# Six key tiles of five attention passes, and half of each state-space output product, computed from rounded pieces

## Chip, core and metric

One Trainium2 chip, one core. The metric is the device time of one execution in microseconds (us). The core has TensorE (PE, matrix products), VectorE (DVE), ScalarE (ACT), GpSimd (POOL), SyncE (SP), which starts the transfers, and DMA queues. Each engine takes its instructions in program order; semaphores hold them back where data of another engine are needed.

## What is computed

Two layers over one sequence of 128 tokens with 512 channels, all in float32. Layer 0 is cross attention (32 heads, 4 key heads) over 2048 context rows and the 128 tokens, then an attention with compressed keys, then a mixture of three experts. Layer 1 is cross attention (32 heads, 8 key heads) over 2048 context rows, then a state-space block, then a linear layer of signs. The parts that the change touches:

```python
# cross attention, both layers
q = latents @ Wq;  k = hidden @ Wk;  v = hidden @ Wv
attn = softmax(q k^T / sqrt(128))
x = x + (attn @ v) @ Wo
# state-space block, end: 8192 channels in 16 blocks of 512
g = y * silu(gate)                       # gated output, normalised per group of 1024
x = x + (g * rsqrt(mean(g^2) + 1e-5) * norm_w) @ out_proj_w.T
```

## The kernel before, in words

**Two ways to multiply.** A plain float32 product of a 128x128 by a 128x512 tile is one matmul instruction (two rows in the trace). The other way, `three_passes` (L512), splits both factors: `hi` is the value rounded to the type F32R by a copy on ACT, `lo` the rest, taken by a subtraction on DVE or POOL. Three matmuls, hi by hi, hi by lo and lo by hi, then stand for the product.

**Attention.** `attention_plan` writes one list of steps for a whole layer; every engine walks the list and issues the steps that are its own, so the list sets the order on each engine. There are eight passes g = 0 to 7, each for four heads (512 columns), over 17 key tiles of 128 in layer 0 and 16 in layer 1. Pass g takes exponentials and products with the values for its own heads, while it already makes the scores of pass h = g+1, in iterations i. Of iteration i: `S h k` is the score product of key tile k (three passes, PE, k = i-3 in the passes of this text), `KEEP` its copy to memory (ACT, L904), `MAX` the running maximum (DVE, L1028); `S` of tile k+2 writes the bank that `MAX` of tile k has read. `SUB` and `EXP g i` (ACT, L909) make the weights, `SUM` adds them up on POOL (L1103), `PV g k` is the product with the values (PE, plain in most passes, L812). In layer 0, pass 3, and in layer 1, passes 1, 3 and 5 (`ROUNDED`), PV goes by three passes instead: `HI` rounds the weights on ACT (L917) and `LO` takes the rest on POOL (L1108), and PV of a tile comes two iterations after its LO. Passes 0, 2 and 4 of layer 1 also split the values for the rounded pass after them, four tiles at a time: `VHI` on ACT (L924) and `VLO` on POOL (L1114) at i = 2, 5, 8 and 11. `K 1`, `K 2`, `K 3` are products for new keys (12 matmuls each), ahead of i = 4, 8 and 12. At the end of a pass stand `QA` (16 rows of matmuls for new queries, where another pass follows) and `SUMT`, which turns the finished sum (L823).

**State-space block.** Iteration i of 17 handles block i. On PE: `turn_out(i-1)` (L1710), `conv_proj` (L1663), `mix_heads` (L1700), `out_proj(i-1)` (L1720: four plain products with the output weights `s_w`), `heads_turned(i+1)` (L1674), `gate_proj(i+1)` (L1685 to L1690, three passes, of which the last four matmuls wait for `gate_lo`). On ACT, at the end of an iteration, `decays`; then `gate_tanh`, `outputs_turned` (L1846), `split_gate` (L1857). On POOL `split_gate` (L1948, four subtractions) and `skip` (L1911). Weights of 1 MB come into eight slots by DMA.

## Time and profile before

| | us |
|---|---|
| median of three runs (1174.98 to 1179.31) | 1177.65 |
| profiled execution, its own time | 1179.72 |
| span of the profiled execution | 1177.9 |
| PE busy | 1142.3 (97%) |
| DVE, ACT, POOL busy | 748.1, 646.8, 551.0 |

Times in the trace count from the start of the span. The busy time of an engine is a union of its instructions; matmuls overlap at their ends, so what one of them costs is read from start to start.

### The profile page before, as it was taken

The numbers are of one execution on the slowest core, as the hardware profiler recorded it, in microseconds if no ns is written. First come the engines' busy times: TensorE is split into PE (matmuls) and PEld (weight loads), VectorE is DVE, ScalarE is ACT, GpSimd is POOL, SyncE is SP. The second block draws the span as 40 slices with busy tenths as digits, with TensorE's granted clock in tenths as the row PEclk, the third lists the DMA queues.
The fourth block names the chain that finished last, engine by engine and source line by source line (L and its number), as shares of the span: only waits on it lengthen the run. The fifth ranks groups of instructions, "written<-read, shape, count | busy, mean of one in ns | idle before, by whom it ended". The sixth has DMA issues, their size and how long they took to land.

```text
span 1177.9 us, 17410 instructions
## 1 busy us (share of the span) xinstructions
PE 1142.3 (97%) x5975; PEld 859.1 (73%) x5975; DVE 748.1 (64%) x1371; ACT 646.8 (55%) x1305; POOL 551.0 (47%) x453
## 2 busy tenths in 40 slices
PE   8999999999999898999999999999999989999998
PEld 6966768976664466796788689778965587877875
DVE  5376695457677583447645764575466587887784
ACT  5355564545555373236544645455444478887872
POOL 0054765745556200005673757367645445565561
PEclk9999999999999999999999999999999999999999
DMA  8012032022014763201202120212018297888820
GB/s 298 1 37 72 9 99 72 1 72 63 19 36 150 272 229 118 72 10 55 72 10 63 39 79 10 72 30 70 10 36 293 72 326 270 294 315 281 306 90 10
DMA packets 73328, 130.52 MB, mean 111 GB/s; under 512 B 6279, under 2 KB 17034, under 8 KB 72986
## 3 DMA queue, kind: packets, MB, share of 16 engines
q1 hardware_dynamic: 73242, 129.41, 32.7%
q8 instruction: 49, 0.80, 0.3%
q14 instruction: 37, 0.30, 0.1%
HBM read 129.07 MB, written 0.33 MB: 110 GB/s over the span
## 4 chain that ended last, share of the span: by engine, by line
PE 89%; DVE 5%; ACT 3%; issue 2%; DMA 1%; SPq 0%; POOL 0%; POOLq 0%; DVEq 0%; ACTq 0%
PE banks L812 14%; PE banks L516 14%; PE banks L517 14%; PE banks L518 14%; PE banks L1663 5%; PE banks L834 5%; PE banks L727 5%; PE banks L1720 4%; PE banks L1700 2%; PE banks L1685 1%; PE banks L1686 1%; PE banks L1690 1%; PE banks L1460 1%; PE banks L1477 1%; DVE s_conv L1989 1%
## 5 line engine op out<-in xcount | busy, mean ns | idle before, releaser
L1103 POOL TENSOR_TENSOR total<-total,scores 128x512 f32<-128x512 f32 x239 | 311.3, 1303 | 62.7 <-ACT scores L909 47.2
L1028 DVE TENSOR_TENSOR top<-top,banks 128x512 f32<-128x512 f32 x248 | 170.3, 687 | 212.9 <-ACT scores L904 210.2
L904 ACT ACTIVATE scores<-banks 128x512 f32<-128x512 f32 x264 | 157.2, 595 | 223.1 <-PE banks L518 216.2
L812 PE MATMUL banks<-scores,values 128*128 128x512 f32 x398 | 198.8, 593 | 2.5 <-ACT scores L909 2.5
L909 ACT ACTIVATE scores<-scores 128x512 f32<-128x512 f32 x264 | 165.2, 629 | 56.9 <-DVE scores L1044 54.0
L1044 DVE TENSOR_TENSOR scores<-scores,banks 128x512 f32<-128x512 f32 x264 | 176.2, 679 | 1.5 <-PE banks L786 1.5
L516 PE MATMUL banks<-q_hi,k_hi 128*128 128x512 f32 x264 | 156.9, 594 | 1.9 <-DVE q_lo L938 1.2
L1100 POOL COPY total<-scores 128x512 f32<-128x512 f32 x16 | 9.8, 612 | 236.4 <-ACT scores L909 236.4
L1948 POOL TENSOR_TENSOR gate_lo<-s_w,gate_hi 128x512 fp32r<-128x512 f32 x64 | 93.4, 1492 | 51.1 <-ACT gate_hi L1857 51.1
L516 PE MATMUL banks<-wv_hi,ctx_hi 128*128 128x256 f32 x392 | 112.6, 287 | 1.2 <-DVE wv_lo L938 1.2
L518 PE MATMUL banks<-wv_hi,ctx_lo 128*128 128x256 f32 x392 | 110.9, 283 | 0.0
L517 PE MATMUL banks<-wv_lo,ctx_hi 128*128 128x256 f32 x392 | 110.9, 283 | 0.0
L517 PE MATMUL banks<-q_lo,k_hi 128*128 128x512 f32 x264 | 104.1, 394 | 0.0
L812 PEld LDWEIGHTS banks<-scores,values 128*128 128x128 f32 x398 | 74.8, 189 | 39.3 <-issue 14.3
L518 PE MATMUL banks<-q_hi,k_lo 128*128 128x512 f32 x264 | 103.4, 392 | 0.0
L516 PE MATMUL banks<-ctx_hi,wk_hi 128*128 128x512 f32 (+1 forms) x208 | 93.5, 449 | 1.1 <-DVE ctx_lo L559 1.1
L516 PEld LDWEIGHTS banks<-q_hi,k_hi 128*128 128x128 f32 x264 | 49.9, 189 | 46.4 <-issue 30.7
L518 PE MATMUL banks<-ctx_hi,wk_lo 128*128 128x512 f32 (+1 forms) x208 | 79.6, 383 | 0.0
L517 PE MATMUL banks<-ctx_lo,wk_hi 128*128 128x512 f32 (+1 forms) x208 | 79.4, 382 | 0.0
L516 PEld LDWEIGHTS banks<-wv_hi,ctx_hi 128*128 128x128 f32 x392 | 74.9, 191 | 4.3 <-DVE wv_lo L938 1.6
L517 PEld LDWEIGHTS banks<-wv_lo,ctx_hi 128*128 128x128 f32 x392 | 75.0, 191 | 2.7 <-issue 1.0
L1663 PE MATMUL banks<-xlnT,s_w 128*128 128x128 f32 x640 | 75.8, 278 | 0.3 <-ACT xlnT L496 0.3
(302 smaller groups left out, 2185.4 us busy)
## 6 DMA issues: line engine op xcount, KB each, us to landing
s_w<-s_in SPq DMA_DIRECT2D x36, 1024.0 KB, 6.8
ring<-Wq SPq DMA_DIRECT2D x64, 256.0 KB, 4.3
ring<-Wo SPq DMA_DIRECT2D x64, 256.0 KB, 2.8
s_w<-s_out SPq DMA_DIRECT2D x16, 1024.0 KB, 5.7
m_wo<-m_wo SPq DMA_DIRECT2D x8, 1024.0 KB, 7.5
s_acum<-acum_rows SPq DMA_DIRECT2D x16, 512.0 KB, 6.6
e_w<-e_w SPq DMA_DIRECT2D x6, 1024.0 KB, 11.2
ring<-Wk SPq DMA_DIRECT2D x12, 256.0 KB, 3.9
```

The lines of the kernel that those rows point to most:

```text
L516: pe.matmul(dst, w_hi, m_hi, start=start and n == 0, stop=False)
L517: pe.matmul(dst, w_hi, m_lo, start=False, stop=False)
L518: mm = pe.matmul(dst, w_lo, m_hi, start=False, stop=stop and n == len(pairs) - 1)
L727: mm = pe.matmul(dst[:, h * P:(h + 1) * P], w[c][:, h * P:(h + 1) * P], xlnT[:, c, :], start=(c == 0), stop=(c == 3))
L812: pe.matmul(banks[:, OUT_BANKS[g % 2], :], values[:, tile, kv * P:(kv + 1) * P], scores[:, u % SLOTS, :], start=(tile == 0), stop=(tile == ...
L904: nc.scalar.activation(scores[:, u % SLOTS, :], banks[:, u % SCORE_BANKS, :], ACT.Copy).then_inc(self.sem("s_kept"), 1)
L909: nc.scalar.activation(s, s, ACT.Exp).then_inc(self.sem("exps"), 1)
L1028: ins = nc.vector.tensor_tensor(top[:], top[:], s, ALU.max)
L1044: nc.vector.tensor_tensor(s, s, banks[:, MAX_BANK, :], ALU.add).then_inc(self.sem("subs"), 1)
L1103: ins = nc.gpsimd.tensor_tensor(total[:], total[:], s, ALU.add)
L1663: mm = pe.matmul(banks[:, conv_bank(m), t * P:(t + 1) * P], w[:, c, t * P:(t + 1) * P], xlnT[:, c, :], start=(c == 0), stop=(c == 3))
L1948: ins = nc.gpsimd.tensor_tensor(gate_lo[:, c, :], s_w[:, n % NSLOT, c, :], gate_hi[:, c, :].bitcast(F32), ALU.subtract)
```

## The change

Two things are done, each by three passes instead of a plain product. (1) In layer 0, pass 5, and in layer 1, passes 0, 2, 4 and 6 (`MIXED`), PV of the key tiles 3, 5, 7, 9, 11 and 13 goes by three passes: 30 products. Their weights get a HI and a LO step; the values of these tiles are split by new steps `ZHI` (ACT) and `ZLO` (POOL) at i = 3, 6, 9 and 12, one or two tiles each; their PV moves two iterations back. (2) In each of the 16 blocks of the state-space output, tiles 2 and 3 of the four go by three passes: 32 products. `split_out` rounds half of the weights (ACT, 128x1024) and takes the rest (POOL, two of 128x512, written over the slot); ACT writes half of the turned outputs rounded, and `rests_turned` takes the rest on DVE (two of 128x128). Some buffers of the block lie at other addresses.

```diff
+        pieces = range(tiles) if rounded else MIXED_TILES if g in MIXED[layer] else ()
-            if rounded and 1 <= i <= tiles:
+            if i - 1 in pieces:
                 plan += [("HI", g, i - 1)]
...
+            if g in MIXED[layer] and i in (3, 6, 9, 12):
+                plan += [("ZHI", g, i // 3 - 1), ("ZLO", g, i // 3 - 1)]
...
-                plan += [("LO", g, i - 1)] if rounded else [("PV", g, i - 1)]
-            if rounded and 3 <= i:
+                plan += [("LO", g, i - 1)] if i - 1 in pieces else []
+            if i - 3 in pieces:
                 plan += [("PV", g, i - 3)]
+            if 1 <= i <= tiles and i - 1 not in pieces:
+                plan += [("PV", g, i - 1)]
...
 ROUNDED = ((3,), (1, 3, 5))
+MIXED = ((5,), (0, 2, 4, 6))
+MIXED_TILES = (3, 5, 7, 9, 11, 13)
...
+                    elif kind == "ZHI":
+                        g, j = e[1:]
+                        act.wait_ge(self.sem("v_out"), t.at("v_out"))
+                        if g + 1 in ROUNDED[self.layer]:
+                            act.wait_ge(self.sem("lo"), self.halves_read)
+                        act.wait_ge(self.sem("pv"), self.before.get("pv", 0) + g * self.tiles)
+                        k = self.mixed_tiles(j)
+                        nc.scalar.activation(self.mixed_hi(g)[:, k, :], values[:, k, 0:P], ACT.Copy
                                              ).then_inc(self.sem("hi"), 1)
...
+                    elif e[0] == "ZLO":
+                        g, j = e[1:]
+                        pool.wait_ge(self.sem("hi"), t.at("hi"))
+                        k = self.mixed_tiles(j)
+                        nc.gpsimd.tensor_tensor(rounded_values[:, k, 0:P], values[:, k, 0:P],
+                                                self.mixed_hi(g)[:, k, :].bitcast(F32), ALU.subtract
+                                                ).then_inc(self.sem("lo"), 1)
...
-                for t in range(4):
-                    mm = pe.matmul(banks[:, 0, :], s_gT[:, b % 2, t, :], w[:, t, :],
-                                   start=(b % 2 == 0 and t == 0), stop=(b % 2 == 1 and t == 3))
-                mm.then_inc(sem("s_used"), 1)
+                for t in range(2):
+                    pe.matmul(banks[:, 0, :], s_gT[:, b % 2, t, :], w[:, t, :],
+                              start=(b % 2 == 0 and t == 0), stop=False)
+                pe.wait_ge(*reach("out_lo", b + 1))
+                pe.wait_ge(*reach("s_gT_rest", b + 1))
+                rests = out_lo[:, s_item["O", b] % NSLOT]
+                three_passes(pe, banks[:, 0, :], [(rounded_gT[:, b % 2, t, :], gT_rest[:, b % 2, t - 2, :],
+                                                   out_hi[:, t - 2, :], rests[:, t, :]) for t in (2, 3)],
+                             start=False, stop=(b % 2 == 1)).then_inc(sem("s_used"), 1)
...
+            def split_out(b):
+
+                n = s_item["O", b]
+                act.wait_ge(*reach(f"s_w_in{n % NSLOT}", (n // NSLOT + 1) * 16))
+                if b:
+                    act.wait_ge(*reach("s_used", s_item["O", b - 1] + 1))
+                nc.scalar.activation(out_hi[:], s_w[:, n % NSLOT, 2:4, :], ACT.Copy).then_inc(sem("out_hi"), 1)
```

GpSimd, layer 1, pass 2, from the third VLO (the step at i = 8) to the end of the pass, before; `v_lo` rows are VLO, `total` rows SUM:

```order
L1114 TENSOR_TENSOR v_lo<-values,v_hi 128x512
L1103 TENSOR_TENSOR total<-total,scores 128x512 x3
L1114 TENSOR_TENSOR v_lo<-values,v_hi 128x512
L1103 TENSOR_TENSOR total<-total,scores 128x512 x6
L1100 COPY total<-scores 128x512
```

The same place now; `p_lo` rows are LO (of tiles 7, 9 and 11), `rounded_values` rows ZLO:

```order
L1172 TENSOR_TENSOR v_lo<-values,v_hi 128x512
L1154 TENSOR_TENSOR total<-total,scores 128x512
L1159 TENSOR_TENSOR p_lo<-scores,p_hi 128x512
L1166 TENSOR_TENSOR rounded_values<-values,rounded_values 128x2x128
L1154 TENSOR_TENSOR total<-total,scores 128x512 x2
L1159 TENSOR_TENSOR p_lo<-scores,ctx_hi 128x512
L1172 TENSOR_TENSOR v_lo<-values,v_hi 128x512
L1154 TENSOR_TENSOR total<-total,scores 128x512
L1166 TENSOR_TENSOR rounded_values<-values,rounded_values 128x128
L1154 TENSOR_TENSOR total<-total,scores 128x512
L1159 TENSOR_TENSOR p_lo<-scores,ctx_lo 128x512
```

LO of tile 7 has come in directly behind that VLO and the sum of tile 7; by the end of the pass (two sums, LO of tile 13 and two sums follow) GpSimd has four LO and two ZLO more than before.

TensorE, layer 1, pass 2, the same iterations i = 8 to 10, before: S of tiles 5, 6 and 7, with one plain PV (tiles 7, 8, 9) behind each:

```order
L516 MATMUL banks<-q_hi,k_hi 128x512
L517 MATMUL banks<-q_lo,k_hi 128x512
L518 MATMUL banks<-q_hi,k_lo 128x512
L812 MATMUL banks<-scores,values 128x512
L516 MATMUL banks<-q_hi,k_hi 128x512
L517 MATMUL banks<-q_lo,k_hi 128x512
L518 MATMUL banks<-q_hi,k_lo 128x512
L812 MATMUL banks<-scores,values 128x512
```

And now, from PV of tile 5 behind S of tile 5 up to PV of tile 7 (its third matmul follows):

```order
L535 MATMUL banks<-ctx_lo,rounded_values 128x512
L536 MATMUL banks<-p_lo,rounded_values 128x512
L537 MATMUL banks<-ctx_lo,rounded_values 128x512
L535 MATMUL banks<-q_hi,k_hi 128x512
L536 MATMUL banks<-q_lo,k_hi 128x512
L537 MATMUL banks<-q_hi,k_lo 128x512
L851 MATMUL banks<-scores,values 128x512
L535 MATMUL banks<-q_hi,k_hi 128x512
L536 MATMUL banks<-q_lo,k_hi 128x512
L537 MATMUL banks<-q_hi,k_lo 128x512
L535 MATMUL banks<-p_hi,rounded_values 128x512
L536 MATMUL banks<-p_lo,rounded_values 128x512
```

Between S of tile 5 and the first matmul of PV of tile 7 there are now PV of tile 5 (three matmuls), S of 6, PV of 8 and S of 7, and that PV waits for LO of tile 7.

ScalarE, the end of the state-space block (blocks 14 and 15), before; `s_sq` is the square, `s_gT` rows are `outputs_turned`:

```order
L1830 ACTIVATE s_sq,s_var<-s_g 128x512
L1837 ACTIVATE s_gate<-banks 128x512
L1846 ACTIVATE s_gT<-banks,s_nw 128x128 x4
L1830 ACTIVATE s_sq,s_var<-s_g 128x512
L1846 ACTIVATE s_gT<-banks,s_nw 128x128 x4
```

And the last five of these steps now:

```order
L1910 ACTIVATE rounded_gT<-banks,s_nw 128x128 x2
L1894 ACTIVATE s_sq,s_var<-s_g 128x512
L1930 ACTIVATE out_hi<-s_w 128x1024
L1910 ACTIVATE s_gT<-banks,s_nw 128x128 x2
L1910 ACTIVATE rounded_gT<-banks,s_nw 128x128 x2
```

`out_hi`, which waits for the product of block 14, stands ahead of the turned outputs of block 15.

## Rows read from the trace of the kernel before

**Rows 1.** The page: span, busy time, and the chain that ended last, by engine.

```profile
span 1177.9 us, 17410 instructions
PE 1142.3 (97%) x5975; PEld 859.1 (73%) x5975; DVE 748.1 (64%) x1371; ACT 646.8 (55%) x1305; POOL 551.0 (47%) x453
PE 89%; DVE 5%; ACT 3%; issue 2%; DMA 1%; SPq 0%; POOL 0%; POOLq 0%; DVEq 0%; ACTq 0%
```

**Rows 2.** Timeline of PE, layer 1, pass 2: start, length, line, tiles, count.

```profile
652.19 0.39 PE L516 MATMUL banks<-q_hi,k_hi 128*128 128x512 f32 x1
652.87 1.02 PE L812 MATMUL banks<-scores,values 128*128 128x512 f32 x2
653.73 1.02 PE L834 MATMUL banks<-ring,heads 128*128 128x512 f32 x2
...
662.01 0.39 PE L516 MATMUL banks<-q_hi,k_hi 128*128 128x512 f32 x1
...
680.30 1.95 PE L727 MATMUL banks<-xlnT,ring 128*128 128x128 f32 x16
682.08 0.60 PE L823 MATMUL banks<-const,total 128*128 128x128 f32 x4
```

**Rows 3.** Windows: layer 1, pass 2, start to start of its sum.

```profile
core 0: us, PE busy (x) PEld busy (x) DVE busy (x) ACT busy (x) POOL busy (x), PEclk, DMA share, GB/s
642.50:687.00 44.50, 44.50 (x182) 30.29 (x181) 32.00 (x50) 25.09 (x45) 25.75 (x21) 1.00 0.23 66
```

**Rows 4.** Timeline of ACT, layer 1, pass 2, i = 8 (wait and releaser in brackets).

```profile
662.89 0.60 ACT L904 ACTIVATE scores<-banks 128x512 f32<-128x512 f32 x1 [2.15 <-PE banks L518]
663.39 0.62 ACT L924 ACTIVATE v_hi<-values 128x512 fp32r<-128x512 f32 x1
```

**Rows 5.** Timeline of POOL, layer 1, pass 2, from i = 8 to the pass's end.

```profile
664.09 1.27 POOL L1114 TENSOR_TENSOR v_lo<-values,v_hi 128x512 fp32r<-128x512 f32 x1 [1.74 <-ACT v_hi L924]
665.32 4.16 POOL L1103 TENSOR_TENSOR total<-total,scores 128x512 f32<-128x512 f32 x3
669.45 1.29 POOL L1114 TENSOR_TENSOR v_lo<-values,v_hi 128x512 fp32r<-128x512 f32 x1
670.70 8.99 POOL L1103 TENSOR_TENSOR total<-total,scores 128x512 f32<-128x512 f32 x6
```

**Rows 6.** Timeline of POOL, layer 1, pass 3: an LO and the SUM behind it.

```profile
721.71 1.29 POOL L1108 TENSOR_TENSOR p_lo<-scores,ctx_hi 128x512 fp32r<-128x512 f32 x1
722.96 1.29 POOL L1103 TENSOR_TENSOR total<-total,scores 128x512 f32<-128x512 f32 x1
```

**Rows 7.** Groups of instructions: count, busy us, mean ns, idle before.

```profile
L1948 POOL TENSOR_TENSOR gate_lo<-s_w,gate_hi 128x512 fp32r<-128x512 f32 x64 | 93.4, 1492 | 51.1 <-ACT gate_hi L1857 51.1
L1857 ACT ACTIVATE gate_hi<-s_w 128x1024 fp32r<-128x1024 f32 x32 | 32.4, 1076 | 0.8 <-PE banks L1690 0.8
L917 ACT ACTIVATE p_hi<-scores 128x512 fp32r<-128x512 f32 x33 | 20.7, 626 | 0.2 <-PE banks L518 0.2
```

**Rows 8.** Waits of ACT and POOL, 1000 to 1125 us: total, times, longest.

```profile
ACT s_hs L1823 <- PE banks L1674: 23.7, 11, 2.5
POOL gate_lo L1948 <- ACT gate_hi L1857: 33.0, 10, 4.3
```

**Rows 9.** Timeline of PE and POOL at the end of the state-space block.

```profile
1141.81 3.67 PE L1720 MATMUL banks<-s_w,s_gT 128*128 128x512 f32 x8 [0.26 <-ACT s_gT L1846]
1157.35 3.67 PE L1720 MATMUL banks<-s_w,s_gT 128*128 128x512 f32 x8 [1.33 <-ACT s_gT L1846]
1142.68 5.90 POOL L1948 TENSOR_TENSOR gate_lo<-s_w,gate_hi 128x512 fp32r<-128x512 f32 x4 [2.32 <-ACT gate_hi L1857]
```

**Rows 10.** PE's waits over the whole span, and a window with low clock.

```profile
PE banks L1739 <- DVE s_cT L2000: 2.5, 1, 2.5
PE banks L1674 <- DVE s_chan L2000: 2.2, 2, 1.9
955.00:962.00 7.00, 4.47 (x29) 4.30 (x28) 6.77 (x15) 5.20 (x15) 4.04 (x3) 0.81 1.04 349
```

More of the change, by code:

```diff
@@ L244 @@
     "VLO": {"lo": 1},
+    "ZHI": {"hi": 1},
+    "ZLO": {"lo": 1},
     "PV": {"pv": 1},
@@ L414, in build @@
         s_w = place("s_w", [P, NSLOT, DC, D])
+        out_lo = place("out_lo", [P, NSLOT, DC, D], F32R, at=shared)
+        acum_base = where[0]
         s_acum = place("s_acum", [P, 3, 8, P])
@@ L582, in __init__ @@
                 self.before = before.totals() if before else {}
+                self.products = [self.unit(e) for e in self.plan if e[0] == "PV"]
+                self.rounded = [self.unit(e) for e in self.plan if e[0] == "HI"]
                 self.x_bank = {}
@@ L799, in visit @@
                         three_passes(pe, heads_of(banks[:, OUT_BANKS[g % 2], :]),
-                                     [(v_hi[:, tile, :], v_lo[:, tile, :], self.rounded_slot(u), rest)], start=(tile == 0),
+                                     [(v_pair[0][:, tile, :], v_pair[1][:, tile, :], self.rounded_slot(u), rest)], start=(tile == 0),
                                      stop=(tile == self.tiles - 1)).then_inc(self.sem("pv"), 1)
@@ L1901, in ssm_act @@
                     decays(i + 2, range(4, 8))
+                if i < N_BLOCK:
+                    split_out(i)
             act.wait_ge(*reach("f_w_in", 16))
@@ L1950, in split_gate, with split_out @@
                     ins.then_inc(sem("gate_lo"), 1)
+            def split_out(b):
+                n = s_item["O", b]
+                pool.wait_ge(*reach("out_hi", b + 1))
+                for t in range(2):
+                    ins = nc.gpsimd.tensor_tensor(out_lo[:, n % NSLOT, 2 + t, :], s_w[:, n % NSLOT, 2 + t, :],
+                                                  out_hi[:, t, :].bitcast(F32), ALU.subtract)
+                ins.then_inc(sem("out_lo"), 1)
             pool.wait_ge(*reach("s_xT_hi", 1))
@@ L1967, in ssm_pool @@
                     skip(i + 1)
+                if i < N_BLOCK:
+                    split_out(i)
         def ssm_dve(dve):
```

66 lines of the change are left out of this document (52 added, 14 removed).

## Prediction

> **What bounds the kernel now.** I read the page first: PE is busy for 1142.3 of 1177.9 us, and the chain that ended last lies on it for 89% [rows 1]. Then PE's waits: the longest single one is 2.5 us, and it lies outside the passes that the change touches [rows 10]. The window of layer 1, pass 2 shows PE busy for all of its 44.50 us and POOL for 25.75 [rows 3]. So PE sets the time, and a shorter product is worth what it saves as long as its operands are there. The views that decide are therefore the timelines of the engines that are to supply the new operands: ACT and POOL in an attention pass [rows 4 to 6], and in the state-space block [rows 7 to 9].
>
> **What a rounded product saves.** In the timeline of PE three passes go from 652.19 to 652.87, 0.68 us, and the plain product behind them to 653.73, 0.86 us [rows 2]. Each product moved saves 0.18 us: 30 in attention 5.4 us, 32 in the state-space block 5.8 us, 11.2 us together. I take this from starts, not from the lengths, which overlap.
> By the Trainium skill (FP8 and Floating Point Precision, TensorE Precision Notes) a true float32 product goes through the array four times; with the gap of N/2.4 + 2.5 ns for one pass of N columns (TensorE: Matmul & The Clock Gate, Back-to-back issue gap) four passes of 512 would be 0.86 us and three 0.65, so the 62 products would save 13.3 us. The trace agrees for the plain one and shows 0.68 for the three.
>
> **What a mixed pass adds.** ACT: six HI of 0.63 us [rows 7] and four ZHI of one or two tiles. POOL: six LO of 1.29 us [rows 5, 6] and four ZLO; a ZLO is not in the trace: between nothing and the 1.29 us of a full 128x512; by its columns (a half and a quarter of that) I take 0.65 and 0.4. That is 9.8 us on POOL. Its 18.75 idle us in pass 2 [rows 3] seem room enough. But PV of a tile now waits for its LO, which is only two iterations ahead, and LO stands in POOL's queue behind steps that wait themselves.
>
> **Pass 2 of layer 1, from S of tile 5.** Let S of tile 5 start at 0. It starts right behind K 2, so nothing behind it on ACT and POOL is done yet. PE needs S 5, PV 5, S 6 and S 7 at 0.68 and PV 8 at 0.86 until it wants PV 7: 3.6. POOL has, ahead of LO 7, VLO, and this waits for VHI, which stands behind KEEP 5. Before, S 5 started at 662.01, KEEP at 662.89, VHI at 663.39, VLO at 664.09, the next SUM at 665.32 [rows 2, 4, 5]: VLO at 2.1, SUM 7 at 3.3. A SUM behind another operation costs POOL 1.25 [rows 6], so LO 7 starts at 4.6 and is done at 5.9. **PE stands for 2.3 us.**
> From here POOL has no gap left. A SUM behind a SUM takes longer, since it waits for its own total: three and a VLO from 665.32 to 669.45 make 1.43, 1.43 and 1.26 [rows 5]. The list from LO 7 on: LO 7, ZLO (0.65), SUM 8, SUM 9 (1.43 apart), LO 9, VLO, SUM 10, ZLO (0.4), SUM 11, LO 11, with 1.25 for each other step. LO 9 ends at 10.5, LO 11 at 15.9, and with SUM 12, SUM 13 and LO 13 that one at 19.8. PE: PV 7 at 5.9, S 8, PV 10, K 3 (12 matmuls, four times 0.68), S 9, PV 9 at 11.5 (in time), S 10, PV 12, S 11, and PV 11 is wanted at 14.4: **1.5 us**. PV 13 is wanted at 15.9 + 3 x 0.68 + 0.86 = 18.8: **1.0 us**. Then PV 13, PV 15, S 14, S 15 and QA (680.30 to 682.08, 1.78) [rows 2]: SUMT at 24.5, where it was at 20.07 before. S 5 itself comes earlier: up to it PE has two plain PV less and one rounded more, 1.0 us, of which I leave 0.3 for ACT, where a HI of 0.63 stands ahead of KEEP and so delays MAX and the S that needs its bank. Net +3.8 us. The last SUM ends at 22.5, so SUMT does not wait for it.
> Pass 4 is the same list: +3.8. Pass 0 is, too, but has no product with Wo in it, so POOL comes to i = 8 a little late: +4.1, an estimate. Pass 6 of layer 1 and pass 5 of layer 0 have no VLO. LO 7 is in time there. But at i = 12 ZLO waits for ZHI, which stands behind KEEP 9, the first after K 3; SUM 11 and LO 11 queue behind it. By the same prices LO 11 ends 4.7 behind the start of S 9 where PE wants it at 3.6, and in pass 6 PV 13 misses 1.0 more; in layer 0 the small K 4 hides that, but KEEP there waits for PV of the same iteration, which delays ZHI by 0.7. With 1.1 saved, +1.1 each. **Attention: 3.8 + 3.8 + 4.1 + 1.1 + 1.1 = +13.9 us.**
>
> **State-space block.** Steady blocks: ACT gets one copy of 128x1024, 1.08 us, POOL two subtractions of 1.49 [rows 7], DVE two of 128x128 on operands in PSUM. ACT waits for PE 23.7 us in 11 times, 2.2 a block, POOL 3.3 us a block for ACT [rows 8]; both have room, and `out_lo` is wanted only behind two plain products. So each of 13 steady blocks gives 2 x 0.18 = 0.36: -4.7 us. If a copy, a subtraction or the DVE step were not hidden the first to be late would be the last four matmuls of `gate_proj`, at most by 1.08 a block.
> At the end the cover is gone, as `conv_proj` has stopped. `split_out` and the square root's step stand ahead of the last `gate_lo`, whose start at 1142.68 [rows 9] goes to about 1144.7: 2.0 late. And the last `out_hi` waits for the product of block 14 and stands, with 1.08, ahead of the last turned outputs, for which PE already waits 1.33 us [rows 9]; the last product starts 2.1 late and ends 1.7 late, its three passes counted. **Together -4.7 + 1.7 = -3.0 us.**
>
> **Sum.** +13.9 - 3.0 = +10.9 us. The profiled execution took 1179.72, 2.1 above the median of 1177.65; its span is 1.8 under its own time. I add the sum to the median: **1188.5 us**. A change of 0.5% (5.9 us) is about what can be told from none here.
>
> **Rivals.**
> *The savings come through* (12%). PE is busy wherever one looks, POOL has 18.75 idle us in a pass [rows 3], and the longest waits of PE are not on a product with rounded weights [rows 10], of which the kernel has 65 already. For this LO would have to be early enough: then -11.2 + 1.7 = -9.5, 1168 us. Against it stands that the rounded passes have the matmuls for new values in them as well, which give LO time, and no VLO. It is decided at PV 7 of pass 2: no wait there, and this holds.
> *Stalls at half the size* (14%). If POOL gets through its list faster, as where ACT reaches VHI earlier, the 19.3 us of stall in the sum (13.9 + 5.4) halve: 9.7 - 5.4 - 3.0 = +1.3, 1179 us, 1174 to 1184 with the halves uneven.
> *The clock falls* (12%). The longest wait of PE, 2.5 us, is followed by a lower grant: 0.81 as the mean of the window from 955 to 962, its low part being the level of 1.2 GHz where the rest has 2.4 [rows 10]. A stall of 2.3 us in three passes could do the same; 0.19 of 7 us is 1.3 us of clock lost each time, more if ACT and DVE are then late as well: 1192 to 1197 us. Much of it would fall into time in which PE waits for POOL anyway.
> By the Trainium skill (TensorE: Matmul & The Clock Gate, HAM oscillation) waits between bursts of matmuls make the clock gate throttle again each time, at a price of half the throttled time. The window from 955 agrees.
> *The state-space block gets slower too*: ACT or POOL as its new bound gives at most 1.08 - 0.36 = +0.7 a block, +10 us; I give it 2% and leave it out of the range.
>
> **Chances and range.** Forecast 60%, its own range 1184 to 1193. With 12% and 14% below and 14% above: faster by over 0.5% 0.12, within 0.5% 0.14, slower 0.74. The range that leaves 2 in 10 outside: from 1172, in the second rival's reach, to 1195.
>
> **What the profile of the changed kernel would show.** In layer 1, passes 0, 2 and 4: PE waits of about 2.3, 1.5 and 1.0 us before a rounded PV, released by the LO on POOL, and POOL without a gap from the VLO at i = 8 to the end; pass 2 near 48.3 us long instead of 44.5. In pass 6 and layer 0, pass 5: one or two of about 1 us. State-space blocks 0.36 us shorter each, with a late `gate_lo` and a last product about 1.7 us later at the end. It would be wrong if PV 7 does not wait, if LO takes much less than 1.29 us, or if ACT, with HI ahead of KEEP, makes S wait in every other iteration, which I have put at 0.3 us a pass.

## Result: 1.9% slower, and the profile after

The changed kernel takes 1198.33 us (median of 4 runs, 1197.06 to 1199.80) where the kernel before, run beside it, takes 1176.32 us (1171.12 to 1179.31). The ratio is 1.0187, with a 95% interval of 1.0161 to 1.0213: 22 us slower, where 10.9 us were forecast. The direction was forecast right and the size was not; 1198.3 lies above the range of 1172 to 1195. What follows is read in the two profiled executions, whose spans (1196.6 us and 1177.9 us) differ by 18.7 us.

The head of the page after, which answers to [rows 1]:

```profile
span 1196.6 us, 17815 instructions
PE 1139.4 (95%) x6037; PEld 870.3 (73%) x6037; DVE 759.3 (63%) x1403; ACT 681.0 (57%) x1371; POOL 646.0 (54%) x535
PE 75%; POOL 9%; issue 6%; DVE 5%; ACT 4%; DMA 1%; SPq 0%; POOLq 0%; ACTq 0%; DVEq 0%
```

PE is busy for 2.9 us less than before and the span is 18.7 us longer. POOL, which had no part in the chain before, now has 9% of it, and 95.0 us more work. Windows of the changed kernel, from a pass's first SUM to the next one's: layer 0, pass 5, then layer 1, passes 0, 2, 4 and (up to its end) 6; below them steady state-space blocks and the last 36 us. Columns as in [rows 3]; the granted clock is the third from the right, 1.00 being 2.4 GHz:

```profile
289.40:338.50 49.10, 47.24 (x204) 33.08 (x202) 29.50 (x49) 26.64 (x51) 30.63 (x27) 1.00 0.14 42
539.40:586.50 47.10, 42.13 (x171) 29.10 (x172) 28.75 (x43) 28.61 (x55) 35.55 (x31) 0.96 0.10 29
650.70:701.30 50.60, 46.15 (x188) 32.02 (x187) 32.09 (x50) 28.88 (x55) 35.63 (x31) 0.97 0.19 57
765.47:814.59 49.12, 44.54 (x188) 31.11 (x187) 32.19 (x50) 28.91 (x55) 35.58 (x31) 1.00 0.20 60
878.80:924.00 45.20, 41.00 (x154) 27.55 (x153) 28.01 (x46) 25.02 (x48) 29.38 (x26) 0.99 0.41 145
995.00:1160.00 165.00, 163.86 (x1051) 138.56 (x1050) 140.48 (x317) 149.51 (x341) 138.45 (x103) 1.00 0.79 273
1160.00:1196.00 36.00, 28.54 (x114) 19.57 (x112) 18.45 (x39) 11.17 (x24) 11.68 (x10) 0.86 0.02 8
```

The last 36 us of the kernel before, for comparison:

```profile
1141.70:1177.70 36.00, 30.11 (x119) 18.50 (x119) 19.19 (x42) 11.54 (x25) 8.99 (x7) 0.95 0.02 8
```

Pass 2 was 44.50 us with PE busy throughout [rows 3]; it is now 50.6, with 4.5 us in which PE is idle. Pass 4 runs the same program as pass 2 with about the same waits (4.5 us against 4.3) in 49.1; the 1.5 us between them are the clock (0.97 against 1.00). The waits that make the idle time, for the whole span (total, times, longest):

```profile
PE banks L535 <- POOL p_lo L1159: 17.6, 15, 2.2
PE banks L1779 <- ACT rounded_gT L1910: 3.0, 2, 1.9
PE banks L1748 <- POOL gate_lo L2022: 2.1, 1, 2.1
```

The first and the third were not there before; the second takes the place of the 0.26 and 1.33 us for `s_gT` in [rows 9]. Those on `p_lo` stand in pass 4 ahead of PV 7, PV 11 and PV 13, which the timeline of PE shows with the wait in brackets:

```profile
790.49 0.50 PE L535 MATMUL banks<-ctx_hi,rounded_values 128*128 128x512 f32 x1 [2.18 <-POOL p_lo L1159]
800.52 0.50 PE L535 MATMUL banks<-p_hi,rounded_values 128*128 128x512 f32 x1 [1.14 <-POOL p_lo L1159]
804.88 0.50 PE L535 MATMUL banks<-ctx_hi,rounded_values 128*128 128x512 f32 x1 [1.14 <-POOL p_lo L1159]
```

POOL in the same pass, to be held against [rows 5]. A row without a bracket started as soon as the one above it ended (at `...` rows are left out):

```profile
778.82 1.29 POOL L1172 TENSOR_TENSOR v_lo<-values,v_hi 128x512 fp32r<-128x512 f32 x1 [1.80 <-ACT v_hi L975]
780.07 1.28 POOL L1154 TENSOR_TENSOR total<-total,scores 128x512 f32<-128x512 f32 x1
781.32 0.74 POOL L1166 TENSOR_TENSOR rounded_values<-values,rounded_values 128x256 fp32r<-128x256 f32 x1
782.02 1.30 POOL L1154 TENSOR_TENSOR total<-total,scores 128x512 f32<-128x512 f32 x1
783.27 1.75 POOL L1159 TENSOR_TENSOR p_lo<-scores,p_hi 128x512 fp32r<-128x512 f32 x1
784.98 1.75 POOL L1154 TENSOR_TENSOR total<-total,scores 128x512 f32<-128x512 f32 x1
786.69 1.28 POOL L1172 TENSOR_TENSOR v_lo<-values,v_hi 128x512 fp32r<-128x512 f32 x1
787.94 1.27 POOL L1154 TENSOR_TENSOR total<-total,scores 128x512 f32<-128x512 f32 x1
789.18 1.26 POOL L1159 TENSOR_TENSOR p_lo<-scores,ctx_hi 128x512 fp32r<-128x512 f32 x1
...
814.59 0.61 POOL L1151 COPY total<-scores 128x512 f32<-128x512 f32 x1 [7.10 <-ACT scores L948]
```

The VHI that this VLO at 786.69 needs, on ACT:

```profile
785.68 0.62 ACT L975 ACTIVATE v_hi<-values 128x512 fp32r<-128x512 f32 x1
```

The reader is to see three things. LO 7 (789.18) ends when PV 7 starts. POOL has no gap from the VLO of iteration 5 at 778.82 until its last SUM of this pass: the VLO of iteration 8, at 786.69, comes 0.39 us after its VHI is done (786.30), so it is POOL that is late, though not by much. And between its last SUM and the first of the next pass POOL stands for 7.1 us, since that SUM needs weights that do not exist yet; behind passes 0, 2 and 4 it was under 7.0 us in none of the runs. Of POOL's 18.75 idle us in [rows 3] these 7 were not to be had. (Pass 2 has one gap in the list, 1.44 us ahead of the ZLO at i = 12, whose ZHI waits on ACT behind a KEEP.)

The end of the state-space block, PE: the waits for the turned outputs of block 13, for the last `gate_lo` and for the last turned outputs, where [rows 9] had 0.26 us, nothing and 1.33 us. Above and below the wait for `gate_lo`, the same `mix_heads` step in block 13 and in block 15:

```profile
1144.77 1.90 PE L1758 MATMUL banks<-s_xch,s_mix 128*128 128x64 f32 x16
...
1156.37 1.95 PE L1779 MATMUL banks<-s_w,s_gT 128*128 128x512 f32 x4 [1.14 <-ACT rounded_gT L1910]
...
1164.71 0.83 PE L1748 MATMUL banks<-gate_lo,xT_hi 128*128 128x512 f32 x2 [2.07 <-POOL gate_lo L2022]
...
1166.18 3.52 PE L1758 MATMUL banks<-s_xch,s_mix 128*128 128x64 f32 x16
...
1176.41 1.96 PE L1779 MATMUL banks<-s_w,s_gT 128*128 128x512 f32 x4 [1.89 <-ACT rounded_gT L1910]
```

### The profile page after: what moved, and what is told of

Same layout as the page of the kernel before. It is cut to its first block, busy times and chain, and to the rows that moved or that the text cites. A ratio compares the mean times of both kernels' runs of the same rounds, so it can differ in the third digit from the quotient of the medians.

```text
span 1196.6 us, 17815 instructions
## 1 busy us (share of the span) xinstructions
PE 1139.4 (95%) x6037; PEld 870.3 (73%) x6037; DVE 759.3 (63%) x1403; ACT 681.0 (57%) x1371; POOL 646.0 (54%) x535
## 4 chain that ended last, share of the span: by engine, by line
PE 75%; POOL 9%; issue 6%; DVE 5%; ACT 4%; DMA 1%; SPq 0%; POOLq 0%; ACTq 0%; DVEq 0%
PE banks L535 12%; PE banks L536 12%; PE banks L537 12%; PE banks L851 9%; POOL total L1154 5%; PE banks L1721 5%; PE banks L764 4%; PE banks L873 4%; PE banks L1779 2%; PE banks L1758 2%; POOL p_lo L1159 1%; PE banks L1748 1%; PE banks L1744 1%; PE banks L1743 1%; PE banks L1518 1%
## 5 line engine op out<-in xcount | busy, mean ns | idle before, releaser
L851 PE MATMUL banks<-scores,values 128*128 128x512 f32 x338 | 169.9, 599 | 2.5 <-ACT scores L948 2.5
L535 PE MATMUL banks<-q_hi,k_hi 128*128 128x512 f32 x264 | 147.6, 559 | 2.4 <-DVE q_lo L989 1.2
L851 PEld LDWEIGHTS banks<-scores,values 128*128 128x128 f32 x338 | 63.9, 191 | 36.9 <-issue 14.1
```

Source lines behind the costliest of these rows:

```text
L535: pe.matmul(dst, w_hi, m_hi, start=start and n == 0, stop=False)
L851: pe.matmul(banks[:, OUT_BANKS[g % 2], :], values[:, tile, kv * P:(kv + 1) * P], scores[:, u % SLOTS, :], start=(tile == 0), stop=(tile == ...
```

## Where the 18.7 us of span come from

By the starts of POOL's first SUM of each pass, and in the state-space block by ACT's copies of a block's states, before and after:

| stretch | forecast | measured |
|---|---|---|
| layer 0, pass 5 | +1.1 | +2.0 |
| layer 1, pass 0 | +4.1 | +6.9 |
| pass 2 | +3.8 | +6.1 |
| pass 4 | +3.8 | +4.7 |
| pass 6 | +1.1 | +2.3 |
| **attention** | **+13.9** | **+21.9** |
| up to the first turned output | 0 | -3.2 |
| 13 steady blocks | -4.7 | -4.3 |
| end | +1.7 | +5.1 |

(The difference to 18.7 is what the other stretches moved, some tenths each.) The -3.2 is no gain of the change: the profiled execution of before had two stretches of low clock there, one of them in [rows 10], and that of after had none. It is also why the spans differ by less than the 22 us of the medians: 1179.72 us, the profiled time of before, lies 3.4 us above its median.

## The experiments

Each ratio below is against the kernel before on the same chip. The theory, once the traces had been compared: PE waits because POOL's list is too long from iteration 5 on, with LO 7 behind a VLO as its worst place, and the low clock after the longest waits adds to it. Rivals: ACT, where HI and ZHI stand ahead of KEEP, delays S; the two parts disturb each other; or only the place of VLO matters.

### The two parts apart

`MIXED = ((), ())` leaves out the mixed passes; a bound on the output blocks that are rounded leaves out the other part (`...` marks lines left out, here and in the cuts below):

```diff
+ROUNDED_OUT = 0        # 16, 13 or 14 in the other kernels
...
-                if i < N_BLOCK:
+                if i < ROUNDED_OUT:
                     split_out(i)
```

> The attention part of the change alone; the state-space block is that of the kernel before. Theory (the loss is made in the five mixed attention passes): by the starts of the first SUM of each stage the changed kernel lost 2.0 us in layer 0, pass 5, then 6.9, 6.1, 4.7 and 2.3 us in passes 0, 2, 4 and 6 of layer 1, 21.9 in all, so this kernel is 20 to 23 us slower than the one before (ratio 1.017 to 1.020), as slow as the changed kernel or a little slower, with the same waits of PE on LO: three of 2.35, 1.15 and 1.3 us in each of passes 0, 2 and 4. Rival (part of the loss comes from how the two parts share memory, semaphores or the clock): then it is under 17 us slower.

Measured: 1.0173 (1.0155 to 1.0190), 1197.3 us against 1178.0, and the same stage lengths as the changed kernel (pass 4 49.11, pass 2 50.60), the same 17.6 us of waits on `p_lo`. The attention part makes the loss, within the intervals.

> The state-space part alone, all 16 output blocks in rounded pieces, no mixed pass. Theory: 13 steady blocks give 0.335 us each, 4.4 us, and the last blocks cost 5.1 us, so the time is that of the kernel before within 2 us (ratio 0.998 to 1.002), with the last turned output leaving POOL about 18 us ahead of the end as before plus 5. Rival (the 3.2 us that the changed kernel gained between the last attention pass and the first turned output belongs to this part and is no accident of the clock): then it is 3 us or more faster.

Measured: 1.0012 (0.9990 to 1.0034). The blocks of the steady part are 12.09 us long, before 12.42, so 0.33 us each; from ACT's copy of block 14's states to the end it takes 46.3 us, before 41.2. Gain and loss cancel. The 3.2 us ahead of the first output are in its profiled run as in the changed kernel: no low clock there. In the profiled run with 14 blocks the low clock is back in that part, so it belongs to a run and not to the change.

> State-space part alone, and only in output blocks 0 to 12; blocks 13 to 15 take the plain product as in the kernel before. No mixed pass. Theory (the gain is made in the steady blocks, the loss in the last ones, where no convolution product is left to hide the copies and subtractions): 13 blocks at 0.335 us give 4.4 us and the tail costs nothing, so the time is 3 to 5 us under that of the kernel before (ratio 0.996 to 0.9975). Rival (the tail is late for another reason, as the pieces of memory that moved): it stays within 2 us of the kernel before.

> State-space part alone with rounded products in blocks 0 to 13. Theory (two separate causes of the 5 us at the end: split_out of block 13 stands on POOL ahead of the last gate_lo; the last out_hi stands on ACT ahead of the last turned outputs): only the first is left, so PE waits 2.2 us for gate_lo and not for rounded_gT, and the time is 2 to 3 us above that with 13 blocks and as much under that with 16. Rival (the tail loses for the last block alone): as fast as with 13 blocks.

> The kernel with rounded output products in blocks 0 to 12 and no mixed pass once more, on the same chip as the two kernels beside it. Theory: 0.992 to 0.996 of the kernel before, as measured. Rival (the first result was a lucky draw of the clock): 0.997 or more.

| rounded output blocks | ratio | interval |
|---|---|---|
| 16 | 1.0012 | 0.9990 to 1.0034 |
| 14 | 1.0015 | 0.9999 to 1.0032 |
| 13 | 0.9940 | 0.9920 to 0.9959 |
| 13, again | 0.9957 | 0.9939 to 0.9976 |

13 blocks are faster than both kernels, and than the one before by 5 to 7 us by these ratios, where 4.4 were worked out. PE's waits from 1130 us on, first with 14 blocks, then from 1120 us on with 13:

```profile
PE banks L1749 <- POOL gate_lo L2030: 2.1, 1, 2.1
PE banks L1782 <- ACT s_gT L1918: 1.3, 1, 1.3
PE banks L1787 <- ACT rounded_gT L1918: 1.1, 1, 1.1
```

```profile
PE banks L1782 <- ACT s_gT L1918: 1.5, 2, 1.3
```

The wait for `gate_lo` is there with 14 blocks and gone with 13, as forecast: `split_out(13)` is the one that stands ahead of it on POOL. That of 1.89 us for the last outputs is back at the 1.3 us of before with 14. The 1.1 us for the outputs of block 13, which the forecast did not have, is gone with 13 blocks as well. The rival, that the last block alone loses, is out. But 14 blocks cost as much as 16 and not 2 to 3 us less, so that half of the forecast failed: the profile of 14 blocks has 47.5 us from block 14's states to the end, that of 13 has 39.7, and the clock there is lower with 14. The ends of the runs with 14 and with 13 blocks, the granted clock in the third column from the right:

```profile
1140.00:1178.50 38.50, 30.93 (x114) 19.94 (x112) 17.11 (x36) 9.39 (x22) 7.52 (x6) 0.80 0.02 7
```

```profile
1130.00:1166.50 36.50, 30.31 (x135) 18.64 (x134) 20.98 (x49) 13.38 (x31) 9.54 (x8) 0.99 0.02 8
```

With the waits of 1.1 and 2.1 us there is 0.80 of the clock, without them 0.99. The waits themselves are some 3 of the 7.8 us between 47.5 and 39.7; the low clock is the likely cause of the rest. This rests on one profiled run of each; over all runs the mean clock was 0.986 to 0.995 with 14 blocks and 0.990 to 0.998 with 13.

### The order on POOL

```diff
-                plan += [("VHI", h, i // 3), ("VLO", h, i // 3)]
+                plan += [("VHI", h, i // 3)]
...
                 plan += [("LO", g, i - 1)] if i - 1 in pieces else []
+            if values_split:
+                plan += [("VLO", h, i // 3)]
```

> Attention part alone, with one step moved on POOL: the VLO of an iteration stands behind its SUM and LO and not ahead of them. All operations are the same. Theory (LO 7 is late because it queues behind a VLO that itself waits for VHI on ACT): the wait of 2.35 us ahead of PV 7 is gone in passes 0, 2 and 4, with the clock that it costs in passes 0 and 2; the later two waits of each pass, which come from POOL's backlog and from ZLO, shrink but stay. The kernel is 8 to 14 us slower than the one before, against 20 to 23 for the attention part as changed. Rival (ACT, where HI stands ahead of KEEP, or the amount of work on POOL makes the loss): the order on POOL matters little and it stays 17 us or more slower.

Measured: 1.0189 (1.0174 to 1.0204). As an account of the loss by the place of VLO alone the theory fell: the wait ahead of PV 7 did shrink from 2.18 to 1.16 us, about the length of one VLO less, but that ahead of PV 11 grew from 1.14 to 2.59 us, and pass 4 took 50.4 us.

> Attention part alone, with both kinds of weight step moved on POOL: VLO and ZLO stand behind the SUM and LO of their iteration. All operations are the same and as many. Theory (order on POOL alone): POOL has 18.75 idle us a pass for 9.8 us of new work, so no PV waits for its LO, each of the 30 rounded products gives its 0.18 us, and the kernel is 3 to 6 us faster than the one before. Rival (total work on POOL, backlog): waits of 1 us or more stay ahead of PV 11 and PV 13 and it is 3 us or more slower. Rival (ACT delays S, since HI stands ahead of KEEP): PE's waits on MAX or on the banks of the scores grow, and it is 2 us or more slower with no waits on LO.

Measured: 1.0089 (1.0062 to 1.0117), half the loss, where a gain was forecast. In pass 4 both rivals show: PE waits 0.89 us ahead of PV 11 for LO, and 0.91 us ahead of an S for MAX. Pass 4, and two rows of ACT in it:

```profile
759.62:807.12 47.50, 44.99 (x188) 30.95 (x187) 32.68 (x50) 28.86 (x55) 35.21 (x31) 1.00 0.20 62
```

```profile
783.45 0.42 ACT L977 ACTIVATE rounded_values<-values 128x256 fp32r<-128x256 f32 x1 [1.39 <-issue]
790.38 0.31 ACT L977 ACTIVATE rounded_values<-values 128x128 fp32r<-128x128 f32 x1 [0.73 <-POOL v_lo L1181]
```

These are ZHI. In passes 0, 2 and 4 it writes over the second head's values, which VLO reads (`act.wait_ge(self.sem("lo"), self.halves_read)`), so ACT waits for POOL, with EXP and KEEP behind it in its queue (the 1.39 us end when POOL's VLO does, though the row names no releaser). The prediction has no price for this wait. With VLO put later ACT is held up, and a part of the wait has moved to S.

```diff
-            if (h in ROUNDED[1] if layer else g == 1) and i % 3 == 2 and i // 3 < chunks:
+            if h in ROUNDED[1] and i % 3 == 1 and i // 3 < chunks if layer else g == 1 and i % 3 == 2 and i // 3 < chunks:
```

> Attention part alone in the order of the changed kernel, with one thing moved: VHI and VLO of layer 1 stand in iterations 1, 4, 7 and 10, one earlier than in the changed kernel. Total work is the same, and no VLO stands ahead of LO 7 in its iteration. Theory (the wait at PV 7 comes from the VLO ahead of LO 7, those at PV 11 and PV 13 from POOL's load): the wait of 2.35 us ahead of PV 7 falls to under 1 us, and the two later ones stay at about 1.2 us each; 10 to 15 us above the kernel before. Rival (all of it is load, the place is nothing): PV 7 waits as before and it is 18 us or more above.

Measured: 1.0185 (1.0169 to 1.0200), as much as the rival gave. In pass 4 the wait ahead of PV 7 fell only from 2.18 to 1.64 us and one of 1.92 us came ahead of PV 3, where now a VLO stood in front of LO 3. (In pass 2 the wait at PV 3 was followed by a low clock, and PV 7, reached later by it, did not wait.) A single step's place explains neither the size nor the sum of the waits.

### How much POOL has to do

Now work is taken away and the order kept. The SUM of the mixed passes leaves out three of the four heads, and each LO is made to wait for the SUM ahead of it:

```diff
-                            ins = nc.gpsimd.tensor_tensor(total[:], total[:], s, ALU.add)
+                            w = P if e[1] in MIXED[self.layer] else 512
+                            ins = nc.gpsimd.tensor_tensor(total[:, 0:w], total[:, 0:w], s[:, 0:w], ALU.add)
...
+                        if e[1] in MIXED[self.layer]:
+                            pool.wait_ge(self.sem("sums"), t.at("sums"))
```

> Attention part alone, in the order of the changed kernel, with the SUM steps of the five mixed passes on POOL over 128 of 512 columns (the other three heads of the running total are left out), and every LO of them waiting for the SUM before it. POOL keeps each step and its place, but loses about 0.9 us at each of 15 SUMs a pass; what ACT, DVE and PE do is unchanged. Theory (PE's waits come from POOL's list: its total work behind iteration 8, and at PV 7 the place of LO 7 behind a VLO that waits for VHI): the waits of 1.15 and 1.3 us ahead of PV 11 and PV 13 are gone, that ahead of PV 7 shrinks from 2.35 to about 1.4 us, the clock does not fall any more, and the time is within 4 us of the kernel before, against 20 for the attention part as changed. Rival (ACT, with HI and ZHI ahead of KEEP, makes S late, and POOL only follows): it stays 10 us or more slower.

Measured: 1.0054 (1.0030 to 1.0077), about 6 us above before, where the bound was 4 and the attention part as changed has 20. Pass 4 and its waits:

```profile
756.39:802.36 45.97, 44.02 (x188) 31.27 (x187) 31.58 (x50) 28.86 (x55) 22.99 (x31) 1.00 0.21 63
PE banks L536 <- POOL p_lo L1163: 1.8, 2, 1.5
```

POOL went from 35.6 to 23.0 us, the pass from 49.1 to 46.0, and ACT, with its order and work untouched, made PE wait nowhere in the pass: the ACT rival is out for this order. The clock did not fall in any mixed pass. What is left is a wait of 1.5 us ahead of PV 7, as forecast for the place of VLO, and one of 0.4.

```diff
-                plan += [("LO", g, i - 1)] if i - 1 in pieces else []
+                plan += [("LO" if rounded else "DLO", g, i - 1)] if i - 1 in pieces else []
```

> Attention part alone, with the 30 LO of the mixed passes on DVE instead of POOL, each behind the MAX of its iteration; it overwrites the weights in place, so it waits for POOL's SUM of the same tile. POOL's work falls by 1.29 us for each, DVE's grows by about 0.7. Theory (POOL's list is the bound behind iteration 8): the waits ahead of PV 11 and PV 13 are gone; SUM 7 is still behind VLO, so LO 7 ends 0.6 us earlier at most and PE waits some 1.7 us for PV 7; the time is 0 to 6 us above that of the kernel before. Rival (DVE, which now waits for POOL with SUB and MAX queued behind the LO, carries the delay to S and EXP): waits of PE on MAX or EXP take the place of those on LO, and it is 10 us or more slower.

Measured: 1.0330 (1.0300 to 1.0360), 38 us slower: the theory's number was far off, and what the rival named is seen, DVE passing the delay on. Over the whole span, PE's waits:

```profile
PE banks L537 <- DVE top L1087: 15.2, 22, 0.9
PE banks L537 <- DVE p_lo L997: 9.4, 8, 2.0
```

The DVE step takes 0.69 us but first waits up to 1.88 us for POOL's SUM, with SUB and MAX of the next tiles queued behind. Work was moved off POOL, and the wait on POOL's list came along.

```diff
-            if g in MIXED[layer] and i in (3, 6, 9, 12):
+            if g in MIXED[layer] and i in (3, 6):
...
-MIXED_TILES = (3, 5, 7, 9, 11, 13)
+MIXED_TILES = (3, 5, 7)
```

> Attention part alone with tiles 3, 5 and 7 rounded in the five mixed passes, not 3, 5, 7, 9, 11 and 13: 15 products in place of 30, which save 2.7 us. Theory (each late LO has its own cause): the wait of 2.35 us ahead of PV 7 stays in passes 0, 2 and 4, together with the clock that it costs in one or two of them, and those ahead of PV 11 and PV 13 are gone: 3 times 2.35 less 2.7 makes 4 to 8 us above the kernel before. Rival (POOL has in the later tiles what it is short of, and a wait at PV 7 would otherwise hide what follows): then the time falls to that of the kernel before or under it, or stays above 12.

Measured: 1.0107 (1.0083 to 1.0130), 12 us slower, above the 4 to 8 and at the edge of the rival: PV 7 waits 2.2 us in all three passes as before and nothing waits later, but in the profiled run the clock now falls in all three, and not in one or two. Pass 4, and 2 us of it right behind the start of PV 7, where the clock is at its half level of 1.2 GHz:

```profile
758.50:807.40 48.90, 46.58 (x185) 31.46 (x184) 32.02 (x50) 26.92 (x50) 30.69 (x25) 0.97 0.19 59
784.00:786.00 2.00, 2.00 (x6) 1.10 (x4) 0.00 (x0) 0.00 (x0) 1.86 (x2) 0.53 0.00 0
```

### Spreading the steps

```diff
+            tiles_split = g in MIXED[layer] and i in (3, 5, 7, 9)       # (3, 5, 7, 11) in the wider one
+            if tiles_split:
+                plan += [("ZHI", g, (i - 3) // 2)]
...
+                values_split = h in ROUNDED[1] and i in (1, 3, 5, 7)    # (1, 3, 5, 9) in the wider one
...
                 plan += [("LO", g, i - 1)] if i - 1 in pieces else []
+            if values_split:
+                plan += [("VLO", h, chunk)]
+            if tiles_split:
+                plan += [("ZLO", g, (i - 3) // 2)]
```

> Attention part alone, all 30 products rounded, the same operations, but their steps spread over the pass: in layer 1 VHI and VLO stand in iterations 1, 3, 5 and 7 instead of 2, 5, 8 and 11, and ZHI and ZLO in 3, 5, 7 and 9 instead of 3, 6, 9 and 12 in all five passes; VLO and ZLO stand behind SUM and LO, and ZHI ahead of VHI, so that it waits for a VLO of two iterations before. Theory (what counts is how much POOL has to do behind iteration 8, where it runs without a gap, while it idles ahead of it): 2.6 us of VLO and 0.5 of ZLO leave that stretch and no LO stands behind a step that waits, so PE's waits on LO fall under 1 us each and the time is between 5 us under and 3 us above that of the kernel before, some 8 to 12 us under that with both steps only put behind. Rival (POOL's total of about 36 us a pass against 40 is too tight wherever it stands): waits move to earlier tiles and it stays 8 us or more above the kernel before.

Measured: 1.0079 (1.0062 to 1.0096), over the 3 us of the theory and in reach of the rival's 8, but the waits did not move to earlier tiles. One wait of 2.2 us is left in each of the three passes, ahead of PV 7, and none over 0.3 us behind it. POOL ahead of that PV 7 in pass 4, and what DVE did at the time:

```profile
778.03 1.31 POOL L1173 TENSOR_TENSOR p_lo<-scores,p_hi 128x512 fp32r<-128x512 f32 x1
779.28 1.77 POOL L1168 TENSOR_TENSOR total<-total,scores 128x512 f32<-128x512 f32 x1
781.01 1.75 POOL L1186 TENSOR_TENSOR v_lo<-values,v_hi 128x512 fp32r<-128x512 f32 x1
782.72 0.74 POOL L1180 TENSOR_TENSOR rounded_values<-values,rounded_values 128x256 fp32r<-128x256 f32 x1
```

```profile
779.06 2.55 DVE L1003 TENSOR_TENSOR wv_lo<-ring,wv_hi 128x512 fp32r<-128x512 f32 x2 [0.47 <-ACT wv_hi L916]
```

> Attention part alone, spread as before, but the last VHI and VLO of a pass in iteration 9 instead of 7, and the last ZHI and ZLO in 11 instead of 9. In the first spread version one wait was left in each of passes 0, 2 and 4: 2.3 us ahead of PV 7, with POOL's VLO of iteration 7 (1.75 us) standing between LO 5 and LO 7. Theory (a wait is there where the list of POOL between two LO is longer than PE's between the two PV): without that VLO PV 7 waits 0.6 us or not at all, the clock does not fall behind it, and the VLO meets LO 9 with time to spare; each of the three passes is 43.4 to 45 us long against 46.7 to 47.8 and the time is between 5 us under and 2 us above the kernel before. Rival (no place on POOL is free: the wait reappears ahead of PV 9 or PV 11 with 1.5 us or more): 6 us or more above the kernel before.

Measured: 1.0057 (1.0035 to 1.0079), 5.8 us slower. Pass 4 and PE's waits in it:

```profile
753.40:799.96 46.56, 44.51 (x188) 31.05 (x187) 32.93 (x50) 29.05 (x55) 35.39 (x31) 1.00 0.21 63
PE banks L547 <- POOL p_lo L1173: 1.4, 3, 0.9
```

The wait ahead of PV 7 fell to 0.9 us, as a list shorter by one VLO should make it, but the pass, at 46.56 us, is longer than the 43.4 to 45 forecast: 0.32 us stand ahead of PV 11, 0.22 ahead of PV 13 and 0.49 ahead of an S that waits for MAX. POOL is busy for 35.4 us, stands for 7.1 between two passes, and from iteration 5 on has no gap in this order either; its other idle time, 4.1 us, lies ahead of that. So the last test takes work out and leaves this order:

> Attention part alone in the order of the wider spread, with tiles 3, 5 and 7 rounded instead of six: POOL has 3.9 us of LO and 1.2 us of ZLO less in a pass, PE saves 0.5 instead of 1.1 us. Theory (with six tiles POOL is the bound of the pass: 35.4 us of work, 7.1 us from its last SUM to the next pass's first, and 4 us of early gaps make the 46.6 us): the wait ahead of PV 7, 1.07 us with a ZLO of 1.19 us in POOL's list ahead of it, is gone, as are those ahead of PV 9 to 13, and passes 2 and 4 are 43.9 to 45 us long; the kernel is within 3 us of the one before. Rival (the order itself delays S through ACT or DVE, with VHI and ZHI in early iterations): passes stay at 45.5 us or more and it is 3 to 6 us slower.

Measured: 1.0014 (1.0000 to 1.0027). Pass 4 and its waits:

```profile
751.43:796.17 44.74, 44.42 (x185) 30.69 (x184) 31.72 (x50) 26.99 (x50) 30.64 (x25) 1.00 0.22 65
PE banks L547 <- POOL p_lo L1173: 0.2, 1, 0.2
```

With 30.6 us on POOL in place of 35.4 the waits are gone but for 0.2 us, and the pass is 44.7 us, within 0.3 of the pass before, as expected by the theory and against the rival of 45.5 or more. ACT has 2.1 us less to do as well (27.0 against 29.1), so this run alone does not tell the two engines apart; the run with the shorter SUM, which changed POOL alone, does for the order of the changed kernel. Three products should have brought the pass to 43.9, so 0.8 us are lost in places that these runs do not name.

Each order was also run with 13 rounded output blocks:

> The attention part spread as in the run before, and rounded output products in blocks 0 to 12 alone. If the two parts add up, this is the time of the spread attention part less 5 to 8 us; by the theory 1163 to 1172 us, faster than both kernels. Rival (a gain in one part is given back in the other, as by the clock): no faster than 13 blocks alone, 1169 us, or slower.

> The attention part of the run before with rounded output products in blocks 0 to 12. Theory: the two parts add, so the time is that of 13 blocks alone (0.994 of the kernel before) less 0 to 5 us: ratio 0.989 to 0.995. Rival: the attention part still costs more than its 5.4 us of savings and the ratio is above 0.996.

> The kernel of the run before with rounded output products in blocks 0 to 12: the candidate for a version that beats both kernels and that with 13 blocks alone. Theory: 0.993 to 0.997, no better than 13 blocks alone by more than 2 us, since three tiles save 0.5 us a pass at most. Rival (the three tiles cost something at the boundary of a pass): 0.998 or more.

Measured: 1.0037 (1.0017 to 1.0056), 1.0042 (1.0022 to 1.0063) and 0.9956 (0.9942 to 0.9969). The forecasts of the first two, both faster than the kernel before, failed; that of the third held: it is as fast as 13 blocks alone (0.9957 and 0.9940) and no faster. The first is the sum of its measured parts (1.0079 with 0.994 to 0.996 gives 1.002 to 1.004), the second is over it (1.0057 gives 1.000 to 1.001, and 1.0042 was measured). Its profiled run has a mean clock of 0.990 where the wider spread alone had 0.997, and the stretch between the layers, where both run the same program, takes 168.4 us against 164.4. Why its clock was lower these runs do not show. **The best version is the kernel before with rounded output products in blocks 0 to 12**; no mixed pass that was tried pays.

## Why the prediction was right in direction and wrong in size

**The step that failed is what a stall costs.** The prediction added up the stalls at their bare length and put the low clock behind them at nothing in the sum; and at the end of the state-space block it let two delays overlap. The stalls themselves came out at nearly their forecast size: 19.3 us were in the sum for attention, and PE waited 17.6 us for LO, or about 20 us in the prediction's terms, from start to start, since the matmul ahead of each of the 15 waits then shows its 0.39 us and not 0.23.

- **PE sets the time; a rounded product saves 0.18 us.** Held: 13 blocks of two products each became 0.334 us shorter (forecast 0.36). In attention the same saving is buried under the waits.
- **POOL's 18.75 idle us "seem room enough".** Behind that sentence the prediction worked out waits against it, but never asked how much of the room lies where the work goes. 7.1 us lie between two passes and 4.07 between a pass's first SUM and its first VLO. By this rough count 7.6 are left for the 9.8 that were added.
- **LO 7 behind a VLO that waits for VHI: 2.3 us.** The wait came out at 2.18 (2.34 from start to start), in part by luck. POOL was not free at S 5, as the sum took it to be: it had been running without a gap for 7.9 us when it reached the VLO of iteration 8, two steps of 1.75 us among them, and was 0.39 us behind VHI. So both limits lay close together, and lifting one uncovers the other: with VLO put behind LO 7 the wait was still 1.16 us, where that run's forecast had none.
- **PV 11 1.5 us, PV 13 1.0.** Measured 1.14 and 1.14 (1.3 each from start to start). Sum of the three waits for the pass: forecast 4.8, measured 4.9.
- **Net per pass +3.8: mis-sized.** Pass 4, with no low clock, took +4.7: the 4.9 of stalls, some tenths for the first matmul behind each, which takes 0.50 us and not 0.39, and other small gaps, less 1.08 saved. Passes 0 and 2 had low clock behind their wait of 2.2 us, which cost pass 2 another 1.5 us (+6.1) and pass 0 about as much (+6.9). That is about 3 of the 8.0 us that attention lost beyond the forecast; the first matmuls are, as an estimate from pass 4, 0.1 us at each of 15 waits, 1.5 us; the rest, some 3 us, lies in small gaps and stays open. The clock was a rival of 12%, "1.3 us of clock lost each time", much of which was to fall into time in which PE waits anyway. Of that little was seen: pass 2's later waits were 0.99 and 1.15 us, against 1.14 and 1.14 in pass 4.
- **Pass 6 and layer 0, pass 5, +1.1 each.** Measured +2.3 and +2.0, with waits for LO of 2.1 and 1.8 us, of the size that the forecast had; the net is again the larger one.
- **Steady state-space blocks hidden.** Held: PE busy for 163.9 of 165 us from 995 on.
- **End +1.7: the other step that failed.** The delay of 2.0 for `gate_lo` and that of 2.1 for `out_hi` were taken to overlap. Measured, PE stands 2.07 us for the first, and the second still adds 0.56 to the 1.33 that were there; 0.88 more stand ahead of the outputs of block 13, for which the sum has no term. That is 3.5 us of waits where 2.1 were forecast, less 1.1 that the last three blocks save and 0.5 for two small waits of before that are gone. And behind the wait for `gate_lo` the clock is low (0.86 over the last 36 us against 0.95 before): `turn_out`, `mix_heads` and the two plain products of `out_proj` took 6.8 us there, where in iteration 13 the same steps took 3.5. These 3.3 us had no term at all. Measured in all: +5.1.
- **Rivals.** *The clock falls* gave 1192 to 1197 and is what happened on top of the forecast, with the end. *The savings come through* and *stalls at half the size* did not occur.

What makes the clock fall behind one such wait and not behind the next stays open. By the Trainium skill (TensorE: Matmul & The Clock Gate, HAM oscillation), cited in the prediction, gaps between bursts bring the lower clock back each time. The profiled runs bear this out in part: with three tiles each of the three waits of 2.2 us was followed by a low stretch, with six tiles two of three, with the steps spread two of three; the waits of 0.9 us in the wider spread and of 1.5 us with the short SUM were followed by none in those passes.

## What to carry to other kernels

An engine's idle time in a window is room only where the work can be placed: subtract what it must stand for at the boundaries, and lay its new list end to end from the first point at which its inputs exist. Where that list was as long as the stage, none of the orders tried here freed it, and less work did (three tiles instead of six: from 46.6 to 44.7 us). Savings of 0.18 us per product are worth having where the preparing engines have slack in every block, and not in the last blocks, where nothing is left to hide them. And a wait of 2 us in a stream of matmuls was often, though not always, paid for a second time in clock: a forecast should have a term for it.

## What the runs showed of the hardware

- **POOL and DVE slow each other, by turns.** POOL's 128x512 subtraction or sum takes 1.28 us alone and 1.75 or 1.77 us while DVE runs `wv_lo<-ring,wv_hi`, and the two DVE steps together take 2.55 to 2.69 us instead of 1.29 us (in the kernel with LO on DVE, where POOL ends a SUM at the start of them and then stands). DVE steps with one operand in `banks` keep their 0.68 us beside POOL. The two DVE steps beside the POOL rows of pass 4 above:

```profile
782.88 0.98 DVE L989 TENSOR_TENSOR wv_lo<-ring,wv_hi 128x512 fp32r<-128x512 f32 x1
783.79 1.78 DVE L989 TENSOR_TENSOR wv_lo<-ring,wv_hi 128x512 fp32r<-128x512 f32 x1
```

  By the Trainium skill (SBUF — State Buffer, Who interferes with whom) a VectorE instruction with both inputs in SBUF contends with a GpSimd one that reads SBUF, and the second to start waits until the first is done. The rows agree: POOL's SUM ends at 783.32 and the first DVE step 0.54 us behind it, at 783.86; POOL's LO then ends 1.16 us behind that, at 785.02, the second DVE step at 785.57 and POOL's next SUM at 786.73, each about the length of a lone step behind the one before. The prediction did not count this: it is 0.9 us of the list ahead of LO 7, more than the 0.39 us by which VLO came after its VHI.
- **One fall of the clock cost about 1.5 us**: pass 2 (clock 0.97, 50.6 us) against pass 4 (1.00, 49.1 us) with about the same waits. The same program shows it in one run and not in another: the kernel with 16 rounded blocks and no mixed pass ran between 1172 and 1186 us, at mean clocks of 0.995 to 0.982.
- **The cost of a ZLO**, not in the trace of before, is 0.73 us for 128x256 and 0.46 to 0.48 for 128x128; 0.65 and 0.4 were taken.
